# Loads moved across the seams of a graph layer, linear attention and expert kernel: attention weights into the first pass, first rows and expert weights into the last neighbour pass

## The chip, the cores and the metric

The kernel runs on one core of one Trainium2 chip. A core has five engines with instruction streams of their own: TensorE (PE, matrix products), VectorE (DVE), ScalarE (ACT), GpSimd (POOL) and SyncE (SP), which here only issues transfers. They meet by semaphores. The metric is the device time of one execution in microseconds (us); the kernel before takes 2698.27 us, median of 3 runs (2696.89 to 2700.09).

## The reference

x has 10,000 rows of 512 values. There are 2,500 edges (src, dst), dst drawn so that low rows get more. With `_layernorm` over the row:

```python
xn = _layernorm(x, axis=-1)
x = x + gnn(xn, src, dst) + mix(xn)
x = x + ffn(_layernorm(x))

# gnn, three layers: deg = number of edges into a row, at least 1
h_neigh = segment_sum(h[src], dst) / deg
rst = relu(h @ W_self[l] + h_neigh @ W_neigh[l] + b[l])
h = rst / max(norm(rst), 1e-12)

# mix: 8 heads of 64, z = gamma * (xn @ W + b) + beta for q and k, v = xn @ Wv + bv
phi(z) = (((z @ G1) * (z @ G2)) / 8) ** 2
out = phi_q @ (phi_k.T @ v) / (phi_q @ sum(phi_k) + 1e-6);  out @ Wp + bp

# ffn: 8 experts of width 32, softmax gate, the best two
out = sum over e of (gelu(x @ W1[e] + b1[e]) @ W2[e] + b2[e]) * score[e]
```

## The kernel before

Rows go in 80 tiles of 125, and 20 groups of four tiles. A product in single precision is made of three products of halves `hi` and `lo`, `three` (L86). The work is a chain of stages.

**First pass, "a"** (L210): layer norm; k and q projections and their sketches; the self product of layer 0; the sum of `phi_k` times xn in four accumulators `acc`; and the sorting of the edges by destination, whose results go to DRAM (`edges_sorted`, `dst_sorted`). `phi_q` goes to DRAM, and a copy of x plus bp to `xb` (`copy_rows`, L320, and GpSimd's accumulating transfer, L379). SyncE issues all loads and stores in the order of its program; the last group is written out apart from the loop.

**Chain, "n"** (L1119) is one block with six parts one after another on each engine: `attention_matrix`, then neighbours 0, layer 1, neighbours 1, layer 2, neighbours 2. Each engine runs through its six parts with no barrier between them; only semaphores hold it.

- `attention_matrix` (L989) makes one 512x512 matrix M from `acc`, Wv, bv, `ksum` and Wp, so that the last pass needs `phi_q @ M`. Its `sync` (L1011) issues, in order: `cols` (the sorted edges, 2,500 pieces of four words), Wv, Wp, bv, `after` (the destinations shifted by one, 2,500 single words), `drow` (all destinations, copied to each of 128 partitions), and the weights W_neigh[0]. It ends by splitting M into `m_hi` (ScalarE, L1032) and `m_lo` (VectorE, L1093). VectorE also works out `rows`, the row into which each edge's sum is added.
- `neighbours` (L715) runs over 20 tiles of 125 sorted edges. GpSimd gathers the source rows (L746), eight tiles ahead at the start, and later adds results into `kept_p` (L756). ScalarE and VectorE split the gathered rows. VectorE compares destinations (L840, L841) into `same` and `first_run`, for which it needs `drow`; TensorE sums the rows of one destination (L803) and multiplies with W_neigh (L811). The first part is held by `Start` (L1104 to L1113): TensorE waits for the split weights, VectorE for all of `drow` and for `rows`.
- `layer` (L857) runs over the 80 tiles: ReLU and norm of the last result, transpose, self product; it stores h (`h_out`) and the product (`p_out`).

**Last pass, "d"** (L1182) has memory and semaphores of its own, behind a barrier. It reads three row streams, `pin` (`kept_p`), `qin` (`phi_q`) and `xin` (`xb`), forms x2, normalises it, gates, and runs the experts. SyncE's order is written out at L1257 to L1270: first group of `pin`, `qin`, `xin`, then, once GpSimd has zeroed three buffers (L1297 to L1299), the expert weights in small pieces (W1 in eight loads, each run 32 words long), and only then the second group of rows. The steps of the engines begin at s = -6; GpSimd's `weighted` (L1353) of a tile runs four steps ahead, its norm (L1320) two, `xh` (L1346) one. At s = 0 the expert weights are centred (`hidden_weights`, L1427 and L1509), at s = 2 W2 is split.

## Time and profile before

| what | value |
|---|---|
| timed runs | 2698.27 us median, 2696.89 to 2700.09 |
| profiled execution | 2690.34 us, its span from first to last instruction 2688.8 us |
| TensorE busy | 2507.1 us, 93% of the span |
| VectorE, ScalarE, GpSimd busy | 61%, 42%, 47% |
| granted TensorE clock, mean | 0.970 |
| transfers | 375.39 MB, mean 140 GB/s |
| first pass | until 1185 us |
| chain of six parts | 1192 to 2044 us |
| last pass | from 2055 us |

The page cuts the span into 40 slices and gives TensorE a 9 for nearly all of them; the few others lie in the first slice, at 18 and 19, between the parts of the chain and at slice 31, where the last pass begins. Those stretches are what the rows below look at. In a timeline a row gives the start, the duration, the engine, the line, and the tiles written and read; a bracket gives how long the engine had been idle and whose work ended that. For SyncE's queue (SPq) a duration is that of the issue and not of the transfer: a transfer lands later, and is seen where an engine is released by it.

### The profile page before, as it was taken

What the parts mean: (1) busy time and instruction counts of PE and PEld (TensorE: products, weight loads), DVE (VectorE), ACT (ScalarE), POOL (GpSimd) and SP (SyncE); (2) the same over time, 40 slices, a digit from 0 to 9 for tenths busy, and PEclk for the clock granted to TensorE, in tenths of its full rate; (3) what the DMA queues carried; (4) which work ended last, traced back from release to release, by engine and by line L of the source; (5) the groups of instructions that cost most, each with busy time, mean ns of one, the idle gap of its engine ahead of it and who ended that gap; (6) DMA issues with size and microseconds to landing.
All of it is one profiled execution on the core that took longest, in us unless ns stands there. A gap on an engine that the chain in (4) does not pass through costs nothing. (4 is left out here: it accounts for less than half of the span.)

```text
span 2688.8 us, 46949 instructions
## 1 busy us (share of the span) xinstructions
PE 2507.1 (93%) x13266; PEld 2108.3 (78%) x13266; DVE 1631.7 (61%) x3868; ACT 1126.7 (42%) x2237; POOL 1268.7 (47%) x1681
## 2 busy tenths in 40 slices
PE   5999999999999999967799999799995899999997
PEld 4888888888888888856588878588874788888886
DVE  4555455555455555435555557455663798899896
ACT  2323223323223323223344435344443777777773
POOL 2545344445344444434422247222274767767772
PEclk9999999999999999988899999899997899999999
DMA  6433444333444334455577776677766344444441
GB/s 164 103 93 99 133 113 106 100 92 104 137 103 107 98 92 116 113 96 124 111 242 238 239 220 106 204 241 236 237 139 124 117 131 148 144 136 145 141 143 54
DMA packets 180049, 375.39 MB, mean 140 GB/s; under 512 B 84456, under 2 KB 84584, under 8 KB 176896
## 3 DMA queue, kind: packets, MB, share of 16 engines
q1 hardware_dynamic: 107968, 322.79, 39.4%
q0 software_dynamic: 72000, 51.68, 11.7%
q8 instruction: 33, 0.54, 0.1%
q14 instruction: 48, 0.39, 0.1%
HBM read 174.24 MB, written 220.21 MB: 147 GB/s over the span
## 5 line engine op out<-in xcount | busy, mean ns | idle before, releaser
L572 DVE SCALAR_TENSOR_TENSOR a_ztl<-a_ring,a_zb,a_zth 128x500 fp32r<-128x500 f32 x160 | 116.1, 736 | 349.4 <-ACT a_zth L485 349.4
L88 PE MATMUL n_pp<-w_self_h,n_hth 128*125 128x512 f32 x640 | 266.6, 417 | 0.9 <-DVE n_htl L927 0.9
L90 PE MATMUL a_ring<-a_xth,a_w_lo 128*128 128x500 f32 x640 | 254.5, 398 | 0.0
L89 PE MATMUL n_pp<-w_self_l,n_hth 128*125 128x512 f32 x640 | 253.9, 397 | 0.0
L88 PE MATMUL a_ring<-a_xth,a_w_hi 128*128 128x500 f32 x640 | 249.8, 390 | 4.3 <-issue 4.3
L90 PE MATMUL n_pp<-w_self_h,n_htl 128*125 128x512 f32 x640 | 253.1, 396 | 0.0
L507 ACT ACTIVATE a_gz<-a_ring 125x256 f32<-125x256 f32 x320 | 122.4, 382 | 304.3 <-PE a_ring L90 304.3
L89 PE MATMUL a_ring<-a_xtl,a_w_hi 128*128 128x500 f32 x640 | 249.5, 390 | 0.0
L932 DVE TENSOR_TENSOR n_shared<-n_pp,bias 125x512 f32<-125x512 f32 x160 | 110.7, 692 | 214.2 <-PE n_pp L90 214.2
L943 ACT ACTIVATE n_shared<-n_shared,n_rnorm 125x512 f32<-125x512 f32 x160 | 115.7, 723 | 258.6 <-POOL n_rnorm L908 258.6
L906 POOL TENSOR_SCALAR n_floor<-n_ss 125x1 f32<-125x1 f32 x160 | 37.9, 237 | 390.6 <-DVE n_shared L919 390.6
L485 ACT ACTIVATE a_zth<-a_ring,a_zb 128x500 fp32r<-128x500 f32 x160 | 106.2, 676 | 229.3 <-PE a_ring L90 229.3
L88 PE MATMUL a_ring<-a_g_hi,a_zth 128*125 128x256 f32 x640 | 182.1, 285 | 8.8 <-DVE a_pout L540 6.5
L584 DVE TENSOR_TENSOR a_half<-a_ring,a_gz 125x256 f32<-125x256 f32 x320 | 135.6, 424 | 86.0 <-ACT a_gz L507 80.9
L90 PE MATMUL a_ring<-a_g_hi,a_ztl 128*125 128x256 f32 x640 | 179.9, 281 | 0.0
L89 PE MATMUL a_ring<-a_g_lo,a_zth 128*125 128x256 f32 x640 | 179.7, 281 | 0.0
L756 POOL DMA_INDIRECT kept_p<-n_shared,rows x60 | 124.6, 2077 | 70.4 <-ACT n_shared L787 60.4
L360 POOL TENSOR_SCALAR a_var<-a_mv 125x4 f32<-125x4 f32 x20 | 4.8, 238 | 303.2 <-DVE a_mv L552 303.2
L89 PEld LDWEIGHTS a_ring<-a_xtl,a_w_hi 128*128 128x128 f32 x640 | 121.6, 190 | 27.5
L90 PEld LDWEIGHTS n_pp<-w_self_h,n_htl 128*125 128x125 f32 x640 | 119.5, 187 | 30.1
L88 PEld LDWEIGHTS a_ring<-a_xth,a_w_hi 128*128 128x128 f32 x640 | 120.8, 189 | 27.8 <-issue 4.6
L90 PEld LDWEIGHTS a_ring<-a_xth,a_w_lo 128*128 128x128 f32 x640 | 121.0, 189 | 24.4
(239 smaller groups left out, 7675.1 us busy)
## 6 DMA issues: line engine op xcount, KB each, us to landing
n_shared<-kept_p SPq DMA_DIRECT2D x80, 448.0 KB
kept_h<-n_shared SPq DMA_DIRECT2D x80, 448.0 KB
kept_p<-n_shared SPq DMA_DIRECT2D x80, 448.0 KB
kept_xb<-in_x SPq DMA_DIRECT2D x20, 1000.0 KB, 6.3
kept_xb<-bp POOLq DMA_DIRECT2D x20, 1000.0 KB, 23.1
a_x<-in_x SPq DMA_DIRECT2D x20, 896.0 KB
kept_h<-a_xn SPq DMA_DIRECT2D x40, 448.0 KB
kept_p<-a_pout SPq DMA_DIRECT2D x40, 448.0 KB
```

The costliest lines, as they stand in the source:

```text
L88: pe.matmul(out, a_hi, b_hi, start=first, stop=False)
L89: pe.matmul(out, a_hi, b_lo, start=False, stop=False)
L90: return pe.matmul(out, a_lo, b_hi, start=False, stop=last)
L360: pool.tensor_scalar(var[:, :], mv[:, :, 1], LN_EPS, None, ALU.add).then_inc(var_done, 1)
L485: act.activation(zt[0][:, m, :], ring[m][:, 0:GT], ACT.Identity, bias=zb[:, i, m:m + 1]).then_inc(done, 1)
L507: act.activation(gz[:, b, :].rearrange("p (a r) -> p a r", a=2), ring[n][0:PT, :].rearrange("p (a m r) -> p a m r", a=2, m=2)[:, :, 0, :], ...
L572: dve.scalar_tensor_tensor(zt[1][:, m, :], ring[m][:, 0:GT], zb[:, i, m:m + 1], zt[0][:, m, :].bitcast(F32), ALU.add, ALU.subtract).then_i ...
L584: dve.tensor_tensor(half[:, j % 2, b * 2 * P:(b + 1) * 2 * P].rearrange("p (a r) -> p a r", a=2), ring[n][0:PT, :].rearrange("p (a m r) -> ...
L756: pool.indirect_dma_start(out=k.ps[l][:, :], in_offset=None, in_=z[:, q, :], compute_op=ALU.add, out_offset=bass.IndirectOffsetOnAxis(ap=k ...
L906: pool.tensor_scalar(floor[:, jn:jn + 1], ss[:, jn:jn + 1], NORM_EPS2, None, ALU.max).then_inc(floor_done, 1)
L932: dve.tensor_tensor(pout[:, j, :], pp[j % 2][0:PT, :], k.bias[0:PT, l, :], ALU.add).then_inc(p_done, 1)
L943: act.activation(h[:, jn, :], pin[:, jn, :], ACT.Relu, scale=rnorm[:, jn:jn + 1]).then_inc(h_done, 1)
```

## The change

Three groups of edits.

In the first pass Wk, W_self and Wq are now loaded into the kept buffers `k.wv` and `k.wp`, and in the last group, when these are split, Wv, Wp and bv are loaded there, ahead of that group's `copy_rows`. `attention_matrix` no longer loads them. It loads 502 columns of `drow` first, then `after`, then W_neigh[0], and then four parts of 500 columns. VectorE waits for the first part at the start and for the others at its fifth tile (`row_there`). `m_hi` and `m_lo` are no longer made in `attention_matrix` but at steps 4 to 7 of neighbours 0.

In the last neighbour pass SyncE, once all of h is stored, loads the last pass's first group of `qin` and `xin` and the expert weights (`load_last`). The buffers are kept across the barrier: `qin`, `xin`, `pin`, `res` in `k.shared`, the weights in `k.wv` and `k.wp`. GpSimd zeroes two of them ahead of the gathers.

The last pass loads `pin` only; its GpSimd zeroes `sh` at s = -3, behind the second `weighted`, instead of at its head. Its waits for the first group of `qin` and `xin` and for the weights are gone.

```diff
@@ first pass, SyncE
             def body(g):
+                if is_last(g):
+
+                    sp.wait_ge(wt.lo_done, 3)
+                    sp.dma_start(k.wv[:, :, :], arg["L0_mix_Wv"].rearrange("(c p) n -> p c n", p=P)).then_inc(next_in, 16)
+                    sp.dma_start(k.wp[:, :, :], arg["L0_mix_Wp"].rearrange("(c p) n -> p c n", p=P)).then_inc(next_in, 16)
+                    sp.dma_start(k.bv[:, :], arg["L0_mix_bv"].rearrange("(c p) -> p c", p=P)).then_inc(next_in, 16)
                 copy_rows(g)
@@ neighbours, ScalarE and VectorE
+            if l == 0 and J <= s < J + C:
+                start.split_hi(act, s - J)
...
+            if l == 0 and J <= s < J + C:
+                start.split_lo(dve, s - J)
             m, q = s + 2, j % 2
+            if l == 0 and m == J:
+                start.row_there(dve)
@@ attention_matrix
+    first = GT + 2
     def sync(sp):
         sp.dma_start(cols[:, :, :], k.edges_sorted.rearrange("(t p) c -> p t c", p=PT)).then_inc(cols_in, 16)
-        sp.dma_start(wv[:, :, :], arg["L0_mix_Wv"].rearrange("(c p) n -> p c n", p=P)).then_inc(loaded, 16)
-        sp.dma_start(wp[:, :, :], arg["L0_mix_Wp"].rearrange("(c p) n -> p c n", p=P)).then_inc(loaded, 16)
-        sp.dma_start(bv[:, :], arg["L0_mix_bv"].rearrange("(c p) -> p c", p=P)).then_inc(loaded, 16)
+        sp.dma_start(k.drow[:, 0:first], k.dst_sorted[0:first, :].rearrange("e o -> o e").partition_broadcast(P)).then_inc(row_first, 16)
         sp.dma_start(after[:, :], k.dst_sorted[1:E + 1, :].rearrange("(t p) o -> p (t o)", p=PT)).then_inc(after_in, 16)
-        sp.dma_start(k.drow[:, :], k.dst_sorted.rearrange("e o -> o e").partition_broadcast(P)).then_inc(row_in, 16)
         ahead.load(sp)
+        for i in range(1, T // J):
+            part = slice(i * GT + 2, (i + 1) * GT + 2)
+            sp.dma_start(k.drow[:, part], k.dst_sorted[part, :].rearrange("e o -> o e").partition_broadcast(P)).then_inc(row_in, 16)
...
-            act.wait_ge(m_done, c + 1)
-            act.activation(m_hi[:, c, :], mf[:, c, :], ACT.Copy).then_inc(hi_done, 1)
...
-        for c in range(C):
-            dve.wait_ge(hi_done, c + 1)
-            dve.tensor_tensor(m_lo[:, c, :], mf[:, c, :], m_hi[:, c, :].bitcast(F32), ALU.subtract).then_inc(lo_done, 1)
@@ chain
+        def load_last(sp):
+
+            for i in range(2):
+                load_pair(sp, k.qin, k.phi_q, 0, 2 * i, last_in)
+                load_pair(sp, k.xin, k.xb, 0, 2 * i, last_in)
+            sp.wait_ge(last_zero, 2)
+            sp.dma_start(k.w1_raw[:, :, FE:FG], arg["L0_ffn_Wg"].rearrange("(c p) e -> p c e", p=P)).then_inc(last_in, 16)
+            for e in range(NE):
+                sp.dma_start(k.w1_raw[:, :, e * HE:(e + 1) * HE], arg["L0_ffn_W1"][e].rearrange("(c p) f -> p c f", p=P)).then_inc(last_in, 16)
...
             l2.sync(sp)
+            l2.rows_ready(sp)
+            load_last(sp)
             z2.sync(sp)
+            sp.wait_ge(last_in, 16 * (4 + 4 + NE + 2 + 4))
...
             l2.gpsimd(pool)
+            pool.memset(k.w2_raw[:, FE // P, :], 0.0).then_inc(last_zero, 1)
+            pool.memset(k.b1_raw[:, :], 0.0).then_inc(last_zero, 1)
             z2.gpsimd(pool)
@@ last pass, SyncE
             for i in range(2):
                 load_pair(sp, pin, k.ps[2], 0, 2 * i, p_in[i])
-                load_pair(sp, qin, k.phi_q, 0, 2 * i, q_in[i])
-                load_pair(sp, xin, k.xb, 0, 2 * i, x_in[i])
-            sp.wait_ge(zeroed, 3)
-            sp.dma_start(w1_raw[:, :, FE:FG], arg["L0_ffn_Wg"].rearrange("(c p) e -> p c e", p=P)).then_inc(w_in, 16)
-            for e in range(NE):
-                sp.dma_start(w1_raw[:, :, e * HE:(e + 1) * HE], arg["L0_ffn_W1"][e].rearrange("(c p) f -> p c f", p=P)).then_inc(w_in, 16)
...
@@ last pass, GpSimd
-            pool.memset(w2_raw[:, HC, :], 0.0).then_inc(zeroed, 1)
-            pool.memset(b1_raw[:, :], 0.0).then_inc(zeroed, 1)
-            pool.memset(sh[:, :, :], 0.0).then_inc(zeroed, 1)
...
+                if isinstance(s, int) and s == -3:
+                    pool.memset(sh[:, :, :], 0.0).then_inc(zeroed, 1)
```

The first place is SyncE's queue at the start of the chain. This is the order before, with `n_m_cols` the sorted edges and `n_w_raw` the buffer that W_neigh lands in:

```order
L1012 DMA n_m_cols<-kept_edges_sorted 125x20x4
L1013 DMA n_shared<-in_L_mix_Wv 128x4x512
L1014 DMA n_shared<-in_L_mix_Wp 128x4x512
L1015 DMA n_m_bv<-in_L_mix_bv 128x4x1
L1016 DMA n_m_after<-kept_dst_sorted 125x20x1
L1017 DMA drow<-kept_dst_sorted 128x2502
L164 DMA n_w_raw<-in_L_gnn_W_neigh 128x4x512
L164 DMA n_w_raw<-in_L_gnn_W_self 128x4x512
```

And now, in the same place:

```order
L1028 DMA n_m_cols<-kept_edges_sorted 125x20x4
L1029 DMA drow<-kept_dst_sorted 128x502
L1030 DMA n_m_after<-kept_dst_sorted 125x20x1
L164 DMA n_w_raw<-in_L_gnn_W_neigh 128x4x512
L1034 DMA drow<-kept_dst_sorted 128x500 x4
L164 DMA n_w_raw<-in_L_gnn_W_self 128x4x512
```

Three loads have left, a part of `drow` has come ahead of `after`, and the rest of it stands behind W_neigh.

The second place is the same queue at the head of the last pass. Before, the expert weights (`in_L_ffn_...`) stood between the first and the second group of rows:

```order
L107 DMA d_xin<-kept_xb 112x1024
L107 DMA d_xin<-kept_xb 13x1024
L1263 DMA d_w_raw<-in_L_ffn_Wg 128x4x8
L1265 DMA d_w_raw<-in_L_ffn_W 128x4x32 x8
L1266 DMA d_b_raw<-in_L_ffn_b 128x256
L1268 DMA d_w_raw<-in_L_ffn_W 128x2x512
L1270 DMA d_w_raw<-in_L_ffn_b 8x512 x3
L107 DMA d_qin<-kept_phi_q 112x1024
L107 DMA d_qin<-kept_phi_q 13x1024
```

And now, from the end of `load_last` over the branch into the last pass, with `shared` the kept buffer of the rows and `wp` that of W2 and b1:

```order
L1166 DMA wp<-in_L_ffn_b 128x256
L1168 DMA wp<-in_L_ffn_W 128x2x512
L1170 DMA wp<-in_L_ffn_b 8x512 x3
L128 UNCONDITIONAL_BRANCH
L1294 UNCONDITIONAL_BRANCH
L107 DMA shared<-kept_p 112x1024
L107 DMA shared<-kept_p 13x1024
L107 DMA shared<-kept_p 112x1024
L107 DMA shared<-kept_p 13x1024
L107 DMA shared<-kept_phi_q 112x1024
L107 DMA shared<-kept_phi_q 13x1024
L107 DMA shared<-kept_p 112x1024
```

The weights are issued ahead of the branch into the last pass, and there four loads of `pin` are followed at once by the second group of `qin`.

The third place is ScalarE at the end of `attention_matrix` and the first steps of neighbours 0. Before, with `w_neigh_h` the first half of W_neigh and `n_shared` the copies of M:

```order
L168 ACTIVATE w_neigh_h<-n_w_raw 128x2048
L1030 ACTIVATE n_shared<-n_pt 128x512
L1032 ACTIVATE m_hi<-n_shared 128x512
L1030 ACTIVATE n_shared<-n_pt 128x512
L1032 ACTIVATE m_hi<-n_shared 128x512
L1030 ACTIVATE n_shared<-n_pp 128x512
L1032 ACTIVATE m_hi<-n_shared 128x512
L1030 ACTIVATE n_shared<-n_pp 128x512
L1032 ACTIVATE m_hi<-n_shared 128x512
L773 ACTIVATE n_splith<-n_got 125x512 x2
L781 ACTIVATE n_aggsh<-n_agg 128x504
```

And now:

```order
L168 ACTIVATE w_neigh_h<-n_w_raw 128x2048
L1046 ACTIVATE shared<-n_pt 128x512 x2
L1046 ACTIVATE shared<-n_pp 128x512 x2
L785 ACTIVATE n_splith<-n_got 125x512 x2
L795 ACTIVATE n_aggsh<-n_agg 128x504
L785 ACTIVATE n_splith<-n_got 125x512
L795 ACTIVATE n_aggsh<-n_agg 128x504
```

The four `m_hi` are gone from between the copies of M; each now stands once behind a `n_splith`, from the fifth step on, and the matching `m_lo` on VectorE stand between the sums `n_agg` and the split of the next tile.

The prediction also speaks of VectorE in such a step. This is the first of them now; before, the same rows stood there without `m_lo`:

```order
L862 TENSOR_TENSOR n_aggsl<-n_agg,n_aggsh 128x504
L841 SCALAR_TENSOR_TENSOR n_agg<-n_first_run,n_agg,acc 128x126 x4
L1126 TENSOR_TENSOR m_lo<-shared,m_hi 128x512
L854 TENSOR_TENSOR n_splitl<-n_got,n_splith 125x512
L858 TENSOR_SCALAR n_same<-drow,dst 125x126
L859 TENSOR_SCALAR n_first_run<-drow 128x126
L862 TENSOR_TENSOR n_aggsl<-n_agg,n_aggsh 128x504
```

`m_lo` has come in ahead of the two operations, `n_splitl` and `n_same`, that the next sum of TensorE waits for.

## Rows read from the trace of the kernel before

**Rows 1.** Table of stretches: us, busy us and count by engine, clock, DMA share, GB/s.

```profile
1196.00:1209.00 13.00, 2.56 (x13) 2.16 (x11) 3.19 (x9) 0.00 (x0) 9.93 (x8) 0.63 1.06 240
...
1236.00:1300.00 64.00, 61.55 (x318) 52.28 (x319) 44.34 (x131) 28.54 (x47) 40.66 (x23) 0.92 0.52 89
```

**Rows 2.** Timeline of SyncE's queue, seam one: start, us, queue, line, out<-in, count.

```profile
1191.96 0.27 SPq L1012 DMA_DIRECT2D n_m_cols<-kept_edges_sorted  x1
1192.28 3.25 SPq L1013 DMA_DIRECT2D n_shared<-in_L_mix_Wv  x1
...
1196.67 0.79 SPq L1016 DMA_DIRECT2D n_m_after<-kept_dst_sorted  x1
1197.50 20.02 SPq L1017 DMA_DIRECT2D drow<-kept_dst_sorted  x1
1217.56 0.44 SPq L164 DMA_DIRECT2D n_w_raw<-in_L_gnn_W_neigh  x1
```

**Rows 3.** Timeline of TensorE, seam one; in brackets idle before and what ended it.

```profile
1209.68 3.78 PE L1047 MATMUL n_pt<-n_shared 128*128 128x128 f32 x16 [11.12 <-DMA n_m_bv<-in_L_mix_bv]
...
1221.99 3.78 PE L1051 MATMUL n_pt<-n_shared,n_m_kv 128*128 128x512 f32 x4 [5.52 <-DVE n_m_kv L1087]
1225.56 2.17 PE L1051 MATMUL n_pp<-n_shared,n_m_kv 128*128 128x512 f32 x4
1236.44 0.45 PE L803 MATMUL acc<-n_same,n_splith 125*128 125x126 f32 x1 [8.71 <-DVE n_same L840]
```

**Rows 4.** Timeline of VectorE, seam one.

```profile
1198.38 1.28 DVE L1066 COPY n_shared<-n_pp 128x512 f32<-128x512 f32 x2
1218.44 0.18 DVE L1069 TENSOR_TENSOR n_m_inner<-n_m_cols,n_m_after 125x20 f32<-125x20 f32 x1 [18.79 <-DMA n_m_after<-kept_dst_sorted]
...
1219.94 0.98 DVE L1087 TENSOR_TENSOR n_m_kv<-n_pt,n_m_outer 64x64 f32<-64x64 f32 x4
```

**Rows 5.** Timeline of ScalarE, seam one.

```profile
1227.51 1.91 ACT L168 ACTIVATE w_neigh_h<-n_w_raw 128x2048 fp32r<-128x2048 f32 x1 [33.47 <-DMA n_w_raw<-in_L_gnn_W_neigh]
...
1233.38 0.63 ACT L1032 ACTIVATE m_hi<-n_shared 128x512 fp32r<-128x512 f32 x1
```

**Rows 6.** Timeline of GpSimd, last group of the first pass.

```profile
1140.12 2.18 POOL L379 DMA_DIRECT2D kept_xb<-bp  x1 [9.99 <-DMA kept_xb<-in_x]
1154.18 0.61 POOL L385 CAST a_phh<-a_phk 125x512 fp32r<-125x512 f32 x1 [11.88 <-ACT a_phk L500]
```

**Rows 7.** Timeline of SyncE's queue, end of the third layer's matrix pass.

```profile
1953.33 6.77 SPq L112 DMA_DIRECT2D kept_p<-n_shared  x4
```

**Rows 8.** Timeline of ScalarE, last neighbour pass.

```profile
1960.05 0.63 ACT L773 ACTIVATE n_splith<-n_got 125x512 fp32r<-125x512 f32 x1 [6.48 <-DMA n_got<-kept_h,src]
...
1971.90 0.62 ACT L773 ACTIVATE n_splith<-n_got 125x512 fp32r<-125x512 f32 x1
```

**Rows 9.** Timeline of GpSimd, head of the last pass.

```profile
2055.59 2.66 POOL L1299 MEMSET d_sh<- 125x3072 f32 x1
...
2063.15 2.48 POOL L1353 TENSOR_TENSOR d_weighted<-d_qin,ksum 125x512 f32<-125x512 f32 x2 [4.76 <-DMA d_qin<-kept_phi_q]
...
2069.18 1.26 POOL L1353 TENSOR_TENSOR d_weighted<-d_qin,ksum 125x512 f32<-125x512 f32 x1 [2.25 <-DMA d_qin<-kept_phi_q]
...
2082.02 1.27 POOL L1353 TENSOR_TENSOR d_weighted<-d_qin,ksum 125x512 f32<-125x512 f32 x1 [5.40 <-DMA d_qin<-kept_phi_q]
```

**Rows 10.** Timeline of ScalarE, head of the last pass.

```profile
2059.56 0.63 ACT L1478 ACTIVATE d_pos<-d_pin 125x512 f32<-125x512 f32 x1 [18.29 <-DMA d_pin<-kept_p]
...
2065.24 0.30 ACT L1491 ACTIVATE d_den_eps<-d_den,d_eps 125x8 f32<-125x8 f32 x1 [4.29 <-DVE d_den L1590]
...
2084.53 0.72 ACT L1441 ACTIVATE d_junk<-d_x,d_nmean 125x512 f32<-125x512 f32 x1 [2.21 <-POOL d_nmean L1314]
```

**Rows 11.** Timeline of VectorE, head of the last pass.

```profile
2077.49 0.69 DVE L1624 SCALAR_TENSOR_TENSOR d_x<-d_b_mix,d_xh 125x512 f32<-125x512 f32 x1 [1.39 <-PE d_b_mix L90]
```

**Rows 12.** Timeline of SyncE's queue, head of the last pass.

```profile
2061.23 11.74 SPq L1265 DMA_DIRECT2D d_w_raw<-in_L_ffn_W  x8
```

82 lines of the change are left out of this document (48 added, 34 removed).

## The prediction, made before the changed kernel had run

> **What bounds the kernel now.** I read the table of stretches first, since TensorE is busy for 93% of the span and the question is where the other 7% lies. The reader is to see there that the seam between the first pass and the first neighbour pass is nearly empty for TensorE: from 1196 to 1209 it works 2.56 of 13 us while the DMA engines are full (share 1.06, 240 GB/s), and from 1236 on it is busy for 61.55 of 64 us [rows 1]. Then SyncE's queue through the seam, in order of time, since the engines wait for loads. The issue of `drow` takes 20.02 us because it stands behind `after`, 2,500 single words; the load of W_neigh is behind it and goes out at 1217.56 only. Wv is held in the same way, 3.25 us, behind `cols`, also 2,500 pieces, when nothing else is moving [rows 2]. Then TensorE, VectorE and ScalarE in order of time, with what ended each wait in brackets: TensorE stood 11.12 us for the loads that end with `bv` and 8.71 us for VectorE, VectorE 18.79 us for the shifted list of destinations `after`, ScalarE 33.47 us for the weights of the neighbour product [rows 3 to 5]. The second place is the head of the last pass: ScalarE begins at 2059.56 when `pin` is there, GpSimd only at 2063.15 when `qin` is, and GpSimd stands another 5.40 us for a load until 2082.02 [rows 9, 10].
>
> **Seam one, part by part.** Wv, Wp and bv leave the seam (2 MB and a bit), `drow` is cut to 502 of its 2,502 columns for the start, and W_neigh goes out ahead of the other 2,000. SyncE starts at 1191.96 as before. `drow`'s first part is held 3.25 us behind `cols` as Wv was, so `after` goes out at about 1195.5.
> What `after` then needs I bound from both sides: 3.25 us, as `cols` alone, or 20.02 us, as before. In between lies a piece of the same trace: TensorE was released by `bv` at 1209.68 and `after` was off the queue at 1217.5, so 8 us with the gathers in the way. I take 8, plus 1.2 us for the 257 KB of `drow` ahead of it at 240 GB/s [rows 1]: 1204.7.
> W_neigh goes out then. Before, it landed 9.9 us after its issue (1217.56 to 1227.51) [rows 2, 5], with 1.25 MB of `drow` ahead of it; 1 MB alone at 240 GB/s and 1 to 2 us of latency is 5.5 to 6. I take 7.5, between: 1212.2.
> From its landing to TensorE's first product it was 1236.44 - 1227.51 = 8.93 us [rows 3, 5]. Four conversions `m_hi` of 0.63 us stood in it (one is in [rows 5]) and move into the neighbour pass, so 6.4 us are left: 1218.6.
> The other branch must not be later. The copies of the transposed matrix end at 1199.66 [rows 4]. The kv products took 6.8 us (two groups of 16, the first 3.78 us [rows 3], the second a little less): 1206.5. VectorE needs 1.5 us from `after` to its first kv addition (1218.44 to 1219.94 [rows 4]) and 2 us for those, so 1208.2. The last products took 5.74 us (1221.99 to 1227.73 [rows 3]): 1214, then copy, split and compare, about 2.5 us: 1216.5. So the two branches end within 2 us of each other, and the first is the later: TensorE starts near 1218.6 instead of 1236.44. **Gain 18 us** (11 to 20: at 11 `after` needs 15 us, at 20 the branch through TensorE sets the start).
> The four `m_hi` and `m_lo` now stand in steps 4 to 7 of the neighbour pass. VectorE has 44.34 busy of 64 us there [rows 1], 1.1 us free in a step of 3.69, and the addition is 0.69 us; but it stands ahead of the split and the compare that TensorE waits for, so I charge 0.25 us a step: **1 us** (0 to 2.8, that is 4 x 0.69). The other four parts of `drow`, 1 MB, go out right behind W_neigh and have until step 2, some 9 us after the start: hidden; if not, VectorE waits at its fifth tile.
>
> **What the early loads cost in the first pass.** They stand ahead of the last group's copy of x on SyncE's queue. GpSimd stood 9.99 us for that copy and issued the accumulation at 1140.12; its next work began at 1154.18 after 11.88 us of idleness [rows 6]. 2.1 MB at 240 GB/s are 8.7 us: the copy would come at 1149, the issue end at 1151. Nothing lost; beyond 3 us more it would delay `phk`, which has several us of its own ahead of the accumulation. The Trainium skill ("DMA: Bandwidth & Descriptors", on queues and completion order) says that each DMA engine consumes one ring's descriptors in order; by it the copy is behind the weights in full, which is the 8.7 us I take. No row here shows it.
>
> **The last neighbour pass.** After its last stores SyncE (free at 1960.10 [rows 7]) now issues 2 MB of `qin` and `xin` and 1.2 MB of expert weights. The first gather was there by 1960.05 [rows 8], before these loads begin; at 1971.90 ScalarE takes the fourth with no wait, and the steps are 3.69 us apart. If gathers get half of 240 GB/s each takes 2.1 us against a 1.5 us issue, so the fourth is there by 1966. **0.5 us** (0 to 25). GpSimd's two memsets (0.53 and 0.32 us before) fall in its idle time ahead of the gathers. Here a rule speaks against the change: the same page's specifications say that pieces below 512 B make the DMA do a read-modify-write, and the weights of the experts come in pieces of 128 B; eight such loads held SyncE 11.74 us before [rows 12]. The page also says that an engine takes turns between the queues packet by packet, by which the gathers keep their share. The first alone would put up to 11.7 us here, the second none of it.
>
> **Seam two.** The last pass begins at the same distance from the end of the scatters: its `pin` is loaded as before, first in the queue, so ScalarE starts as far into the pass as before. What goes is GpSimd's wait for `qin` and the zeroing in front of it. The 2.66 us zeroing of `sh`, which ran from 2055.59, moves behind the second product [rows 9]; with two products of 1.24 us ahead of it, it would end at 2060.3, before the first norm is wanted at 2061.0, after ScalarE's first two operations of the tile. With `den` ready early, ScalarE's `den_eps`, which follows its squares in order, comes at 2061 instead of 2065.24 [rows 10]: 4.2 us. Two tiles later it is 5.7, since GpSimd's third product waited 2.25 us more, for the second pair of `qin` [rows 9], and that wait goes too; less what its moved zeroing and order give back. So `x2` of the first tile comes at 2071.8, not 2077.49 [rows 11]. The centring of the expert weights follows it at once in both. Then GpSimd's fifth product waited until 2082.02 for a load that SyncE could issue only after the expert weights [rows 9, 12]; the mean of the first tile was behind it, and ScalarE's variance began at 2084.53, 2.2 us after `w1h` [rows 10]. Now SyncE is free, and ScalarE goes on when `w1h` is through, 2082.3 - 5.7 = 2076.6: 7.9 us. VectorE waits for the end of that chain one tile on, so most of it counts. **Gain 7 us** (5 to 9).
>
> **Sum.** 18 - 1 - 0.5 + 7 = 23.5 us. Against the profiled execution (2690.34 us, span 2688.8) that makes 2666.8. The three timed runs have a median of 2698.27, 7.9 us more; a shift of two seams does not scale, so the same 23.5 us give **2674.8 us**.
>
> **The rivals.**
> *The gathers hold the short pieces* (12%). `after` shares its DMA engines with eight gathers, and it needs 20 us as before. W_neigh goes out at 1216.7, lands at 1222.2, the start is 1228.6: gain 7.8, in all 7.8 + 5.5 = 13.3, 2685.0 us. For it: the DMA share of 1.06 in that stretch. Against: half of those bytes were Wv and Wp.
> *Most of it is hidden or handed back* (5%). `pin` could turn out to gate the whole head of the last pass, and the start of the neighbour pass to be held by `drow`'s later parts. Gain up to 5 us, 2693 to 2698.
> *Slower: the loads on SyncE's queue starve the gathers* (3%). If gathers moved only when that queue is empty, the last neighbour pass would stand for 3.2 MB at 240 GB/s, 13.3 us, and 11.7 us of short pieces, together 25 us, from its third tile on; in seam one the gathers would come last and the gain be that of the first rival. 25 - 13.3 = 11.7 us slower, 2710 us. It decides from about 13 us of standing. Against it: in the first seam eight gathers and 2 MB of loads were moved at once and nothing waited for a gather there. The page's rule of taking turns is against it as well.
> *Forecast* (80%): 2668 to 2683 us, from gains of 15.5 to 30.
>
> **How the numbers follow.** What a measurement of this kernel can tell from no change is 0.2%, 5.4 us. Forecast and first rival lie beyond it: 92%, and of the second a little: 0.92 faster, 0.05 within, 0.03 slower. The range is 2664 to 2685: at the top it reaches the first rival, at the bottom it takes in half of the 7.9 us by which the profiled execution lies below the timed ones.
>
> **What would show it.** Right: TensorE's first product of the neighbour pass near 1218, W_neigh issued at 1203 to 1206; the first product of GpSimd in the last pass within 1 us of its start; no wait of ScalarE for `n_got` beyond the one there is in the last neighbour pass. Wrong in size: `drow` or W_neigh issued past 1210. Wrong in kind: GpSimd waiting for `kept_xb` past 1154, or gaps of TensorE between 1960 and 2000.

## The result, and the profile of the changed kernel

| | before | changed |
|---|---|---|
| timed runs, same chip | 2699.18 us median (2696.89 to 2701.41, 4 runs) | 2668.56 us median (2667.32 to 2670.40, 4 runs) |
| profiled execution | 2690.34 us, span 2688.8 | 2668.20 us, span 2666.6 |
| mean granted TensorE clock | 0.970 | 0.974 |

The changed kernel is 30.6 us faster: ratio 0.9887, 95% interval 0.9870 to 0.9904. Between the two profiled executions the difference is 22.1 us. Both numbers have to be explained, the 22 by the stages of the trace and the other 8.5 by what differs between executions of one kernel.

SyncE's queue in seam one of the changed kernel (start, us, queue, line, out<-in, count), which answers to [rows 2]:

```profile
1193.43 0.28 SPq L1028 DMA_DIRECT2D n_m_cols<-kept_edges_sorted  x1
1193.76 3.32 SPq L1029 DMA_DIRECT2D drow<-kept_dst_sorted  x1
1197.13 0.32 SPq L1030 DMA_DIRECT2D n_m_after<-kept_dst_sorted  x1
1197.49 4.04 SPq L164 DMA_DIRECT2D n_w_raw<-in_L_gnn_W_neigh  x1
1201.57 2.56 SPq L1034 DMA_DIRECT2D drow<-kept_dst_sorted  x4
```

The issue behind `after` is held 4.04 us, where it was 20.02, so W_neigh is off the queue at 1201.5 and not at 1218. The stage starts 1.5 us later than before (1193.43 against 1191.96): the edge scatters of the first pass are already 1.0 us later in the first group, so most of it was lost before any moved load, and over all profiles of this document the start lies anywhere between 1191.7 and 1193.9, whatever the kernel. From here on I count from the first row of this queue, called the start of the chain.

The engines in the same stretch, in the order TensorE, VectorE, ScalarE (a bracket is idle time and what ended it). They answer to [rows 3 to 5]:

```profile
1201.25 2.05 PE L1060 MATMUL n_pt<-shared,wv 128*128 128x128 f32 x16 [1.31 <-DVE shared L1079]
1203.13 1.95 PE L1060 MATMUL n_pp<-shared,wv 128*128 128x128 f32 x16
1209.07 2.97 PE L1064 MATMUL n_pt<-wp,shared 128*128 128x512 f32 x4 [3.98 <-DVE shared L1099]
1211.82 2.64 PE L1064 MATMUL n_pp<-wp,shared 128*128 128x512 f32 x4
1216.88 0.44 PE L817 MATMUL acc<-n_same,n_splith 125*128 125x126 f32 x1 [2.42 <-DVE n_same L858]
```

TensorE's wait of 11.12 us for `bv` is gone. The two groups of kv products take 3.8 us where they took 6.8. A table of stretches for these products, of the kernel before and then of the changed one (columns as in [rows 1]), shows a different clock:

```profile
1209.68:1216.50 6.82, 6.79 (x32) 6.60 (x32) 0.00 (x0) 0.00 (x0) 0.00 (x0) 0.54 0.69 140
```

```profile
1201.25:1205.10 3.85, 3.83 (x32) 3.64 (x32) 0.00 (x0) 0.00 (x0) 2.93 (x4) 1.00 0.88 195
```

The granted clock was 0.54 there, nearly the lower level of 1.2 GHz, after TensorE had stood 11.12 us; now it is 1.00, the level of 2.4 GHz, after 1.31 us. This is not a settled gain of the change: `outer_first`, below, has the same loads and a wait of 1.12 us, and its row reads

```profile
1201.11:1206.46 5.35, 5.35 (x32) 5.16 (x32) 2.06 (x10) 0.00 (x0) 4.13 (x5) 0.70 0.88 232
```

Over the profiles the products take 3.84 us at 1.00 (five kernels) or 5.33 to 5.54 us at 0.68 to 0.71 (four) behind a wait of 1.0 to 1.3 us, and 5.4 to 6.8 us at 0.54 to 0.69 (four profiles) behind one of 10.5 to 11.2 us. `xh_narrow`, whose seam is that of the changed kernel, is among the 0.69. In the changed kernel the products of M, which follow, ran at 0.68 (5.39 us); where the kv products had 0.68 to 0.71, those of M had 1.00 (3.70 us). What is left is the 3.98 us in front of the products of M. ScalarE:

```profile
1210.34 1.91 ACT L168 ACTIVATE w_neigh_h<-n_w_raw 128x2048 fp32r<-128x2048 f32 x1 [14.82 <-DMA n_w_raw<-in_L_gnn_W_neigh]
```

W_neigh is there 16.9 us behind the start of the chain (35.6 before). TensorE's first neighbour product comes at 1216.88 instead of 1236.44, 23.45 us behind the start of the chain instead of 44.48: a gain of 21.0 us. Two more profiles with this same seam, `seam1_only` and `xh_narrow`, have 22.8 and 22.55, so differences below 1 us in this number are no more than the spread between executions.

The head of the last pass. GpSimd, ScalarE and VectorE of the changed kernel, which answer to [rows 9 to 11]; the pass begins at 2035.55 (2054.86 before):

```profile
2035.90 2.48 POOL L1375 TENSOR_TENSOR d_weighted<-shared,ksum 125x512 f32<-125x512 f32 x2 [0.15 <-POOL d_expert_i L1324]
2038.32 2.66 POOL L1377 MEMSET d_sh<- 125x3072 f32 x1
2042.41 0.23 POOL L1342 TENSOR_SCALAR d_floor<-d_ss 125x1 f32<-125x1 f32 x1 [1.43 <-ACT d_pos L1504]
```

```profile
2040.83 0.63 ACT L1502 ACTIVATE d_pos<-shared 125x512 f32<-125x512 f32 x1 [19.03 <-DMA shared<-kept_p]
...
2042.11 0.28 ACT L1515 ACTIVATE d_den_eps<-d_den,d_eps 125x8 f32<-125x8 f32 x1
...
2057.47 1.09 ACT L1452 ACTIVATE d_w1h<-wv 128x1056 fp32r<-128x1056 f32 x1 [4.24 <-DVE wv L1537]
2058.46 0.71 ACT L1463 ACTIVATE d_junk<-d_x,d_nmean 125x512 f32<-125x512 f32 x1
```

```profile
2053.93 0.69 DVE L1648 SCALAR_TENSOR_TENSOR d_x<-d_b_mix,d_xh 125x512 f32<-125x512 f32 x1 [2.16 <-PE d_b_mix L90]
```

GpSimd's first product is 0.35 us into the pass, where it was 8.3 us in. The moved zeroing of `sh` ends 1.43 us before the first norm is asked for. `den_eps` comes 6.56 us into the pass (10.38 before), the first tile's `x2` 18.38 (22.63), its variance `junk` 22.91 (29.67).

The whole difference of the two profiled executions by stage, each from the start of one row to that of another:

| stretch | before | changed | gain |
|---|---|---|---|
| start to the chain | 1191.96 | 1193.43 | -1.5 |
| chain to first product of neighbours 0 | 44.48 | 23.45 | 21.0 |
| from there to the first norm of layer 1 | 97.39 | 98.15 | -0.8 |
| from there to the last pass (layers 1, 2, neighbours 1, 2) | 721.03 | 720.52 | 0.5 |
| last pass to the fifth tile's `rden` | 36.55 | 29.53 | 7.0 |
| fifth to last tile's `rden` | 543.64 | 545.66 | -2.0 |
| rest of the span | 53.7 | 55.9 | -2.2 |

The last neighbour pass, now with 3.2 MB of loads beside its gathers, takes 80.45 us from ScalarE's first split to its last copy (80.54 before). SyncE's eight loads of W1 in it, and GpSimd at the end of the first pass, which answers to [rows 6]:

```profile
1947.92 22.30 SPq L1165 DMA_DIRECT2D wv<-in_L_ffn_W  x8
```

```profile
1146.27 2.18 POOL L387 DMA_DIRECT2D kept_xb<-bp  x1 [14.80 <-DMA kept_xb<-in_x]
1155.50 0.60 POOL L393 CAST a_phh<-a_phk 125x512 fp32r<-125x512 f32 x1 [7.05 <-ACT a_phk L508]
```

### The profile page after: what moved, and what is told of

It reads as the page before. It is cut to its first block and busy times, and to the rows that moved or that the text cites. A ratio compares the mean times of both kernels' runs of the same rounds, so it can differ in the third digit from the quotient of the medians.

```text
span 2666.6 us, 46949 instructions
## 1 busy us (share of the span) xinstructions
PE 2506.2 (94%) x13266; PEld 2105.8 (79%) x13266; DVE 1635.4 (61%) x3868; ACT 1124.5 (42%) x2237; POOL 1268.1 (48%) x1681
## 5 line engine op out<-in xcount | busy, mean ns | idle before, releaser
L950 DVE TENSOR_TENSOR shared<-n_pp,bias 125x512 f32<-125x512 f32 x160 | 110.7, 692 | 213.8 <-PE n_pp L90 213.8
L961 ACT ACTIVATE shared<-shared,n_rnorm 125x512 f32<-125x512 f32 x160 | 115.8, 724 | 259.6 <-POOL n_rnorm L926 259.6
L768 POOL DMA_INDIRECT kept_p<-shared,rows x60 | 124.0, 2066 | 60.3 <-ACT shared L801 50.5
L89 PEld LDWEIGHTS a_ring<-a_xtl,a_w_hi 128*128 128x128 f32 x640 | 121.4, 190 | 27.5
```

The source lines that it names most:

```text
L89: pe.matmul(out, a_hi, b_lo, start=False, stop=False)
L768: pool.indirect_dma_start(out=k.ps[l][:, :], in_offset=None, in_=z[:, q, :], compute_op=ALU.add, out_offset=bass.IndirectOffsetOnAxis(ap=k ...
L950: dve.tensor_tensor(pout[:, j, :], pp[j % 2][0:PT, :], k.bias[0:PT, l, :], ALU.add).then_inc(p_done, 1)
L961: act.activation(h[:, jn, :], pin[:, jn, :], ACT.Relu, scale=rnorm[:, jn:jn + 1]).then_inc(h_done, 1)
```

## Experiments

My theory was that the two seams' gains simply add: some 21 us in seam one, which come from taking the 2 MB of Wv and Wp from ahead of `after`, and 7 us in the head of the last pass. Rivals were that one half of seam one does it all, and that the rest of the last pass hands the head's gain back or amplifies it.

**The two seams apart.** `seam1_only` leaves `load_last` out:

```diff
-            l2.rows_ready(sp)
-            load_last(sp)
             z2.sync(sp)
@@ last pass: its own loads of qin, xin and the expert weights, zeroing at its head, as before
```

> Seam one as changed (early weights, cut drow, m split moved), last pass loads its own rows and weights as before. Theory (the gains of the seams add, and the last neighbour pass gives and takes nothing): first product of neighbours 0 some 23.5 us behind the start of the chain as in the changed kernel (44.5 before), the pass up to the last pass about 19.3 us shorter than before, and the head of the last pass as before: ScalarE's den_eps 10.4 us behind the last pass's first issue, junk of the first tile 29.7 us behind it. Time 7 us above the changed kernel, about 19 to 20 us below before (ratio to before 0.993). Rival (the last pass gains nothing on its own, because its rows of TensorE hand the head's gain back): time equal to the changed kernel within 2 us.

Measured: 2670.15 us, 28.2 below before (ratio 0.9902, 0.9887 to 0.9917). `seam2_only` keeps `load_last` alone, with the seam of before:

> Only the loads of the last pass are early (in the last neighbour pass); seam one as before. Theory: 44.5 us from the start of the chain to the first product of neighbours 0 as before; den_eps of the last pass 6.6 us behind its first issue instead of 10.4, junk of the first tile 22.9 instead of 29.7; the last neighbour pass 79.8 us long as before; time 7 us below before (ratio 0.9974), possibly 5 to 9. Rival (the early loads cost the last neighbour pass what the head of the last pass gains): the neighbour pass over 2 us longer, time within 2 us of before. Second rival (the rest of the last pass amplifies the head's gain, since the first group's lead carries on): 10 us or more below before.

Measured: 2685.82 us, 12.5 below before (ratio 0.9958, 0.9944 to 0.9973). The landmarks agree with the theory: 22.8 us and 44.4 us to the first neighbour product, `den_eps` 10.09 and 5.48 us into the last pass, `junk` 28.7 and 20.9. ScalarE, first in `seam1_only`, then in `seam2_only`:

```profile
2046.39 0.30 ACT L1527 ACTIVATE d_den_eps<-d_den,d_eps 125x8 f32<-125x8 f32 x1 [3.70 <-DVE d_den L1626]
```

```profile
2063.45 0.63 ACT L1497 ACTIVATE d_pos<-shared 125x512 f32<-125x512 f32 x1 [18.12 <-DMA shared<-kept_p]
...
2064.74 0.28 ACT L1510 ACTIVATE d_den_eps<-d_den,d_eps 125x8 f32<-125x8 f32 x1
```

With its own loads ScalarE stands 3.70 us for `den`; with the early ones it does not. From the start of the chain to the fifth `rden` of the last pass the two gain 21.4 and 6.2 us, together 27.6, and the changed kernel gains 27.8: in these stages the gains add.

But the times don't agree. Both kernels are 6 to 7 us faster against before than these stages say, and together they would be 40.6 us, where the change with both has 30.6. Both miss the expectation of the time, and by the time alone two rivals' signs came: `seam1_only` is within 2 us of the changed kernel, and `seam2_only` is more than 10 us below before. Their mechanisms are not borne out, since the head of the last pass gains in the one kernel and not in the other, as the theory had it. In the profiles the excess lies between the fifth and the last `rden`: 6.8 and 5.1 us less than before in the two kernels, 2.0 us more in the changed one. It is taken up below.

**The two halves of seam one.** `early_w_only` loads Wv, Wp and bv in the first pass and leaves the rest of the seam in its old order (the halves of M in `attention_matrix`, the last pass with its own loads, as before):

```diff
         sp.dma_start(cols[:, :, :], ...).then_inc(cols_in, 16)
-        sp.dma_start(k.drow[:, 0:first], ...).then_inc(row_first, 16)
         sp.dma_start(after[:, :], ...).then_inc(after_in, 16)
+        sp.dma_start(k.drow[:, :], ...).then_inc(row_first, 16)
         ahead.load(sp)
-        for i in range(1, T // J):
...
```

> Seam one with one edit alone: Wv, Wp and bv loaded in the first pass; drow is whole again, behind `after` and ahead of W_neigh; m split in attention_matrix; last pass as before. Theory (what made the short pieces of `after` slow was the 2 MB ahead of them): drow's issue is held some 4 to 5 us, not 20.02; W_neigh goes out near 9 to 10 us behind the start of the chain, has 1.25 MB of drow ahead of it and lands some 10 us later; TensorE's first neighbour product 28 to 31 us behind the start of the chain instead of 44.5 (23.5 in the changed kernel). Gain 13 to 16 us of seam one. Rival (the order and the cut of drow do it): W_neigh out at 24 us or later, gain below 4 us.

`drow_only` has the other half, with Wv, Wp and bv between `cols` and the first part of `drow`:

> Seam one with the other edit alone: first part of drow ahead of `after`, W_neigh ahead of the other four parts; Wv, Wp and bv stay in the seam, behind the sorted edges; m split in attention_matrix; last pass as before. Theory: `after` is still behind 2 MB and the next issue held some 20 us, W_neigh goes out at 25 to 27 us behind the start of the chain, and gains only what the 1.25 MB of drow cost ahead of it: lands 3 to 5 us earlier; gain 3 to 5 us. Rival (the order does it): W_neigh out before 15 us, gain over 10 us.

Measured: 2681.46 us (ratio 0.9935, 0.9917 to 0.9953) and 2684.39 us (0.9944, 0.9926 to 0.9962). SyncE's queue in `early_w_only`, then in `drow_only`:

```profile
1194.15 3.27 SPq L1025 DMA_DIRECT2D n_m_after<-kept_dst_sorted  x1
1197.46 3.23 SPq L1026 DMA_DIRECT2D drow<-kept_dst_sorted  x1
1200.73 0.44 SPq L164 DMA_DIRECT2D n_w_raw<-in_L_gnn_W_neigh  x1
```

```profile
1197.37 1.09 SPq L1022 DMA_DIRECT2D drow<-kept_dst_sorted  x1
1198.50 0.34 SPq L1023 DMA_DIRECT2D n_m_after<-kept_dst_sorted  x1
1198.88 19.81 SPq L164 DMA_DIRECT2D n_w_raw<-in_L_gnn_W_neigh  x1
```

Without 2 MB ahead of it the issue behind `after` is held 3.23 us; with them 19.81, whatever stands next in the queue. The first neighbour product comes at 31.3 and 40.2 us: gains of 13.2 and 4.3 us, both in the expected ranges. Two steps inside `early_w_only` were off and nearly cancelled: W_neigh was off the queue 7.4 us behind the start of the chain, not 9 to 10, and landed 15 us later, not 10. The early weights are the larger part and neither half does it alone. The times say less here: they lie 16.8 and 13.9 us below before, in `drow_only` 8 us more than its stages give, with four runs that range from 2679.70 to 2690.90. With the moved halves of M (2.4 us, next) the parts sum to 19.8 of the 21.0.

**The halves of M.** `m_back` makes them in `attention_matrix` again:

```diff
             act.activation(mf[:, c, :], bank[c][:, :], ACT.Copy).then_inc(m_done, 1)
+            split_hi(act, c)
@@ neighbours 0
-            if l == 0 and J <= s < J + C:
-                start.split_hi(act, s - J)
```

> The changed kernel with one edit undone: the halves m_hi and m_lo are made in attention_matrix again, between the copies of M, not at steps 4 to 7 of neighbours 0. Theory: the start is set by the last product M and by ScalarE behind it, so the halves delay TensorE's first neighbour product by 0.6 to 2.5 us (24 to 26 us behind the start of the chain, 23.5 without), and the neighbour pass gets back 0.8 us (97.4 from its first product to the first norm of layer 1, 98.15 without); net 0 to 2 us slower than the changed kernel. Rival (the move is for nothing or a loss): start unchanged within 0.3 us, so 0.8 us faster.

Measured: first product 25.84 us behind the start of the chain (23.45 without), neighbour pass to the first norm 97.71 (98.15). So the move gives 2.4 us, and 3.3 against the earliest start with the same seam. The 0.4 us that it would cost is not shown: that stretch takes 97.4 to 98.2 us in the profiles with the move and 96.4 to 98.5 in those without. The timed median, 2666.17 us (ratio 0.9887, 0.9866 to 0.9908), is no slower than the changed kernel's; 2 us can't be told from the times. VectorE's `m_lo` went back in the same way as ScalarE's `m_hi`.

**What holds the start now.** `outer_first` only turns VectorE's order:

```diff
-        dve.wait_ge(after_in, 16)
-        dve.tensor_tensor(inner[:, :], cols[:, :, 1], after[:, :], ALU.is_equal).then_inc(edge_step, 1)
         for c in range(C):
             dve.tensor_scalar(outer[:, c, :], ...)
         for c in range(C):
             dve.wait_ge(kv_full, c + 1)
             ...
                 dve.tensor_tensor(kv[one, c, one], bank[c][one, one], outer[one, c, one], ALU.add).then_inc(kv_done, 1)
+        dve.wait_ge(after_in, 16)
+        dve.tensor_tensor(inner[:, :], cols[:, :, 1], after[:, :], ALU.is_equal).then_inc(edge_step, 1)
```

> The changed kernel with VectorE's order turned: outer and the additions to kv come ahead of the wait for `after` (inner, is_last, target, row behind them). Theory: TensorE stood 3.98 us in front of the M products only because the kv additions were queued behind that wait; they now come right behind the kv products, M starts 2 us earlier, near 13.6 us behind the start of the chain instead of 15.6, and the first neighbour product 1 us earlier (22.4 instead of 23.5), where the weights W_neigh, landing 16.9 us behind the start, become the later branch. Rival (W_neigh's landing sets the start already): start unchanged within 0.3 us.

Measured: 2657.10 us (ratio 0.9854, 0.9829 to 0.9879). TensorE in `outer_first`:

```profile
1204.51 1.95 PE L1060 MATMUL n_pp<-shared,wv 128*128 128x128 f32 x16
1207.03 1.98 PE L1064 MATMUL n_pt<-wp,shared 128*128 128x512 f32 x4 [0.57 <-DVE shared L1090]
```

The wait in front of M is 0.57 us instead of 3.98, and M starts 13.65 us behind the start of the chain, as expected, although the kv products ran at 0.70 and took 1.5 us longer than in the changed kernel. The first neighbour product is at 21.95, 1.5 us earlier than in the changed kernel and 0.6 to 0.8 earlier than in the other two profiles of its seam; the theory's 1 us lies between. The time is some 9 us lower by the ratios, whose intervals overlap; most of that is not from here. In front of the first neighbour product ScalarE now works without a gap from the landing of W_neigh (16.0 us) on.

`weights_second` then moves W_neigh up in the queue:

```diff
         sp.dma_start(cols[:, :, :], ...).then_inc(cols_in, 16)
+        ahead.load(sp)
         sp.dma_start(k.drow[:, 0:first], ...).then_inc(row_first, 16)
         sp.dma_start(after[:, :], ...).then_inc(after_in, 16)
-        ahead.load(sp)
```

> outer_first, and W_neigh is issued second in SyncE's queue, behind the sorted edges and ahead of the first part of drow and of `after`. Theory: W_neigh has nothing of `after`'s 2,500 words ahead of it and lands 11 us behind the start of the chain instead of 16.9; `after` comes 1 to 5 us later (13 to 17 us behind the start), which now holds only VectorE's rows; the first neighbour product 20 to 21.5 us behind the start of the chain instead of 23.5, and 2 to 3 us come off the time. Rival (1 MB ahead makes the short pieces slow, as 2 MB did): `after` lands 20 us or more behind the start, VectorE reaches the first compare only then, and the start is 24 us or later: slower than the changed kernel by 1 us or more.

Measured: 2663.44 us (ratio 0.9881, 0.9858 to 0.9904). The rival came true in the start; the time does not show it. W_neigh lands 8.8 us behind the start of the chain, but with its 1 MB ahead of them the 2,500 words of `after` are slow, and the issue behind them is held 10.14 us. VectorE and TensorE in `weights_second`:

```profile
1203.67 0.47 DVE L1090 TENSOR_TENSOR shared<-n_pp,shared 64x64 f32<-64x64 f32 x2 [0.42 <-PE n_pp L1060]
1211.96 0.19 DVE L1092 TENSOR_TENSOR n_m_inner<-n_m_cols,n_m_after 125x20 f32<-125x20 f32 x1 [7.82 <-DMA n_m_after<-kept_dst_sorted]
```

```profile
1216.99 0.44 PE L817 MATMUL acc<-n_same,n_splith 125*128 125x126 f32 x1 [9.10 <-DVE n_same L858]
```

VectorE stands 7.82 us for `after`, and TensorE 9.10 us for VectorE: the start is at 24.9 us, 2.9 later than in `outer_first`. My expectation of 13 to 17 us for `after` was too low; it is 19.9.

So the wait has to leave VectorE's path. `rows_late` is `weights_second` with that block (the wait for `after`, `inner`, `is_last`, `shift`, `target`, `row` and `rows`) moved behind the second tile's compare:

```diff
@@ neighbours, VectorE, end of a step
+            if l == 0 and s == -1:
+                start.rows_late(dve)
@@ attention_matrix
     def at_vector(dve):
         dve.wait_ge(row_first, 16)
-        dve.wait_ge(edge_step, 9)
+        dve.wait_ge(edge_step, 4)
```

> weights_second with VectorE's wait for `after`, and rows behind it, moved from attention_matrix to the end of step -1 of neighbours 0, so that nothing of the start hangs on the 2,500 words. Theory (in weights_second the start was held by that wait alone, 19.9 us behind the start of the chain; W_neigh was split by then): the start is now set by the last product M, ScalarE's copies and first split (16.9 us behind the start of the chain there) and VectorE's split and compare, 17.5 to 19 us, instead of 24.9 in weights_second and 21.95 in outer_first; VectorE then stands up to 2 us for `after` behind its second tile. Time 2 to 4 us below outer_first's by the stages. Rival (the first part of drow is held by the 1 MB as `after` is): VectorE's first compare waits for drow until 20 us or later, start 21 us or later, nothing gained on outer_first.

`rows_late_w3` makes the same move in `outer_first`, where W_neigh is behind `after`:

> outer_first (W_neigh behind `after`) with the same move of `rows` to the end of step -1 of neighbours 0. Theory: here `after` (11.7 us) comes ahead of W_neigh (16 us behind the start of the chain), so the wait for it holds nothing; the start is unchanged, 21.5 to 22.3 us behind the start of the chain. Rival: moving five small operations out of VectorE's way is worth 0.7 us or more (start 21.2 us or earlier).

This set ran on another chip, with before at 2687.98 us, some 11 us less than in the others, so that here the ratios are to be compared: `rows_late` 2646.88 us (ratio 0.9846, 0.9830 to 0.9861) and `rows_late_w3` 2652.95 us (0.9862, 0.9844 to 0.9881). VectorE, then ScalarE, then TensorE in `rows_late`:

```profile
1204.22 2.29 DVE L172 SCALAR_TENSOR_TENSOR w_neigh_l<-n_w_raw,w_neigh_h 128x2048 fp32r<-128x2048 f32 x1
...
1214.08 0.18 DVE L1122 TENSOR_TENSOR n_m_inner<-n_m_cols,n_m_after 125x20 f32<-125x20 f32 x1
```

```profile
1200.73 1.91 ACT L168 ACTIVATE w_neigh_h<-n_w_raw 128x2048 fp32r<-128x2048 f32 x1 [6.53 <-DMA n_w_raw<-in_L_gnn_W_neigh]
1205.40 0.60 ACT L1049 ACTIVATE shared<-n_pt 128x512 f32<-128x512 f32 x1 [2.76 <-PE n_pt L1067]
```

```profile
1210.35 0.30 PE L818 MATMUL acc<-n_same,n_splith 125*128 125x126 f32 x1 [2.41 <-DVE n_same L859]
```

The first product is 18.2 us behind the start of the chain (17.5 to 19 expected), 5.2 us earlier than in the changed kernel; VectorE finds `after` landed when it comes to it. ScalarE now waits for the products of M, which set the start. In `rows_late_w3` the start is 22.45, and W_neigh landed at 16.5: half a microsecond behind `outer_first`, just above the 21.5 to 22.3 expected and within the spread of one seam, so unchanged. So the same move is worth nothing in one order of the queue and, set against `weights_second`, 6.7 us in the other. Of all versions `rows_late` has the lowest ratio; its interval and that of the changed kernel (0.9870 to 0.9904) do not meet, but it overlaps with that of `outer_first`, over which only the 3.7 us at the start are shown.

**The 8 us outside the stages.** The kernel before once more, with a profile:

> The kernel before, unchanged, once more with a profile. Its profiled execution read for the prediction (2690.34 us) lay 4 to 11 us below its timed ones. Theory: the last pass runs in two rhythms that differ from execution to execution, told by VectorE's d_qn (889 ns on average in the quick one, 1,080 and more in the others); an execution near 2698 has its 8 us in the last pass, between the fifth tile's and the last tile's rden (551 us instead of 543.6), the stages before it agreeing within 2 us. Rival (the 8 us lie in the layers or the neighbour passes, or in the granted clock): the last pass as before within 2 us, and the start of the last pass 4 us or more behind 2054.9.

Measured: ten executions from 2692.24 to 2703.49 us, and a profiled one of 2695.68, 5.3 more than the one of the prediction. 2.0 us of it lie before the last pass and 4.6 between the fifth and the last `rden` (548.2 us against 543.6), less 1.2 in the head and at the end. So the larger part is in the last pass, though this was no execution of 2698 us, and the 8 us are not met in full. The mean of `d_qn` between 2150 and 2640 us is 1,064 ns here and was 889 ns. Single ones fall into two groups, 0.68 to 0.75 us and 1.56 to 1.85 us, nearly all of the latter at 1.8. Two of them on VectorE in the last pass of `outer_first`, and GpSimd beside the first:

```profile
2526.32 1.81 DVE L1607 TENSOR_TENSOR d_qn<-shared,d_rden 125x512 f32<-125x512 f32 x1
...
2534.24 0.69 DVE L1607 TENSOR_TENSOR d_qn<-shared,d_rden 125x512 f32<-125x512 f32 x1
```

```profile
2525.03 1.31 POOL L1368 TENSOR_TENSOR d_xh<-shared,d_h 125x512 f32<-125x512 f32 x1
2526.32 1.27 POOL L1375 TENSOR_TENSOR d_weighted<-shared,ksum 125x512 f32<-125x512 f32 x1
```

The long one begins together with `weighted` and outlasts it. It can go the other way round; VectorE and GpSimd in the changed kernel:

```profile
2529.77 0.68 DVE L1607 TENSOR_TENSOR d_qn<-shared,d_rden 125x512 f32<-125x512 f32 x1
```

```profile
2529.76 1.83 POOL L1375 TENSOR_TENSOR d_weighted<-shared,ksum 125x512 f32<-125x512 f32 x1
```

Here `d_qn` takes 0.68 us, and `weighted`, 1.27 elsewhere, takes 1.83: one of the two stands for the other. Running beside each other is not enough to make `d_qn` long, the start decides. VectorE and GpSimd in the changed kernel, where `d_qn` is first by 0.07 us:

```profile
2162.17 0.69 DVE L1607 TENSOR_TENSOR d_qn<-shared,d_rden 125x512 f32<-125x512 f32 x1
```

```profile
2162.24 1.77 POOL L1368 TENSOR_TENSOR d_xh<-shared,d_h 125x512 f32<-125x512 f32 x1
```

`xh`, otherwise 1.3 us, is the long one. Of the 64 `d_qn` of the changed kernel in that stretch 21 began 0.06 to 0.11 us ahead of `xh` and were all short. The 22 long ones began within 0.03 us of `xh` or `weighted`, or, once, 0.28 us behind. Four more began together with `weighted` and it was `weighted` that became long, and 17 met neither. Counted over those 490 us in each profile, beside the time from the fifth to the last `rden`:

| kernel | long `d_qn` | fifth to last `rden`, us |
|---|---|---|
| `rows_late` | 9 of 63 | 534.6 |
| `seam1_only` | 9 of 65 | 536.9 |
| `seam2_only` | 16 of 67 | 538.6 |
| `outer_first` | 10 of 64 | 540.3 |
| `weights_second` | 18 of 64 | 541.8 |
| before | 12 of 68 | 543.6 |
| `rows_late_w3` | 21 of 64 | 544.0 |
| `m_back` | 21 of 64 | 544.1 |
| changed | 22 of 64 | 545.7 |
| `early_w_only` | 23 of 66 | 546.6 |
| `drow_only` | 26 of 67 | 548.2 |
| before, second profile | 22 of 68 | 548.2 |

Kernels whose last pass has the same instructions differ by 11 us here, and one kernel differs from itself by 4.6. The two columns go together roughly, not strictly (`seam2_only` has 16 and 538.6, before 12 and 543.6). To see whether GpSimd's operations make the long ones, `xh_narrow` makes `xh` on 8 of its 512 columns from the third tile on, and so leaves out part of the kernel's work:

```diff
+                    cut = D if isinstance(s, int) and s <= 0 else 8
-                    pool.tensor_tensor(xh[:, jn % 2, :], xin[:, jn, :], h[:, jn % 2, :], ALU.add)
+                    pool.tensor_tensor(xh[:, jn % 2, 0:cut], xin[:, jn, 0:cut], h[:, jn % 2, 0:cut], ALU.add)
```

> The changed kernel with GpSimd's sum xh in the last pass made on 8 of 512 columns from the third tile on (the other columns keep what the first two tiles left: part of the work is left out). It asks what makes VectorE's d_qn last either 0.69 or 1.8 us. Theory (it is GpSimd's two-operand operations on 512 columns at the same time: the long ones all start while xh or weighted runs, and overlap both): with xh narrow only weighted is left to meet, and fewer than 5 of some 65 d_qn are long (22 in the changed kernel), their mean below 780 ns. Rival (the long ones come from VectorE's own inputs or from the loads): 15 or more stay long.

Its `d_qn` between 2150 and 2640 us, and those of `outer_first`:

```profile
L1608 DVE TENSOR_TENSOR d_qn<-shared,d_rden 125x512 f32<-125x512 f32 x63 | 45.9, 728 | 2.2
```

```profile
L1607 DVE TENSOR_TENSOR d_qn<-shared,d_rden 125x512 f32<-125x512 f32 x64 | 55.3, 865 | 2.2
```

Two long ones are left of 22, both while `weighted` runs, and the stretch takes 528.9 us, 16.8 less than in the changed kernel and 5.7 less than in `rows_late`, with this kernel run once. That GpSimd's two-operand operations on 512 columns stretch VectorE's `d_qn` by 1.1 us, when they are not behind it at the start, is shown. How much of the stretch's difference comes from that and how much from GpSimd's lighter step is not. The Trainium skill ("SBUF — State Buffer", on its two separate sides) states it as a rule: VectorE with two inputs from that memory and GpSimd contend for one pair of ports, which whoever starts first keeps for the whole instruction. The rows agree: an operation of 0.69 us that stood for all of one of 1.27 would last 1.96, and 1.81 and 1.83 are measured; and the start decides in both directions. Nor do these runs show what chooses the rhythm of an execution; it is not the changed kernel's edits alone, since kernels that have all of them show from 9 long ones (`rows_late`) to 22, and before itself 12 and 22.

This closes the account as far as it closes. The profile of before that the prediction used had 12 long ones. The timed executions of before are 6.6 to 11 us slower than it; if they look like the second profile, the change's gain of 22.1 us becomes 27.5. The last 3 us stay open. They are not the change's alone: in every changed kernel here the time fell by more than the stages from the start of the chain to the fifth `rden` did, by 2.8 us (the changed kernel) to 12.5 (`outer_first`), while the two profiles of before agree in these stages within 0.2 us.

## Why the prediction was right, step by step

- *`after` is drained 9.2 us after its issue (8, and 1.2 for `drow`, which at 240 GB/s are 1.1), 1204.7.* Measured 8.2, until 1205.35, of which 1.5 us are the later start of the chain. Right. But the 8 us were read as what `after` takes "with the gathers in the way", and it is the bytes ahead of it that decide: the issue behind it is held 3.2 us with nothing but the sorted edges ahead, 3.9 to 4.0 with 257 KB, 10.1 and 10.8 with 1.25 MB, 18.9 to 20.0 with 2 MB, the gathers being issued at the same time in all of them. That the gathers have no part in it is not shown: no run left them out, and in `early_w_only` only two of them had been issued when the hold ended.
- *W_neigh out at 1204.7, landed at 1212.2.* It was off the queue at 1201.5 and landed at 1210.34, from the start of the chain 3.3 us earlier than predicted. The term was mis-sized: I let the issue wait until `after` had landed; it was held 4.04 us, and off the queue 4.6 us earlier than that. The landing then took 8.8 us, not 7.5. The sign "W_neigh issued at 1203 to 1206" did not come.
- *The other branch ends at 1216.5.* Its products of kv were put at 6.8 us, their duration at 0.54 of the clock. In this execution they took 3.8 at 1.00, in others with the short wait up to 5.5, and no run shows what sets it. The branch still came within half a microsecond of the first: ScalarE waited 0.42 and 0.26 us for the last two products of M. The reason is TensorE's 3.98 us wait for VectorE, which stood for `after`; I had 1.7 (1206.5 to 1208.2).
- *Start at 1218.6, gain 18.* 1216.88 and 21.0. The range was 11 to 20; the term came out 1 us above it, by the two points above.
- *1 us for the halves of M in neighbours 0, and `drow`'s later parts hidden.* 0.8 in the changed kernel, 0.4 against `m_back`, both within the spread. The last part of `drow` landed 25.2 us behind the start of the chain, 15 us ahead of the fifth tile's compare.
- *Early loads in the first pass: nothing.* GpSimd waited 14.80 us for the copy of x instead of 9.99, until 1146.27 (1149 predicted), and its next work, at 1155.50, had 7.05 us to spare. Right. The Trainium skill ("DMA: Bandwidth & Descriptors", on queues and completion order) has a ring's descriptors consumed in order. The trace agrees in direction but not in full: the wait for the copy grew by 4.8 us, and 2.1 MB at 240 GB/s would be 8.7.
- *The last neighbour pass: 0.5 us (0 to 25).* Nothing: over the profiles the pass takes 80.2 to 82.0 us with the early loads and 80.3 to 82.8 without. SyncE's eight issues of W1 took 22.30 us there (11.74 in their old place), but the gathers did not wait for them. What the same page's specifications say of pieces below 512 B may be in those 22.30 us, which no run here separates; it did not make the pass longer.
- *Seam two: `den_eps` 4.2 us earlier, `x2` 5.7, `junk` 7.9, in all 7.* From the start of the pass: 3.8, 4.3, 6.8, and 7.0 at the fifth `rden`. Right in the sum, `x2` 1.4 us short.
- *23.5 us in all, and 2674.8.* The profiled executions differ by 22.1, and that this is so near has luck in it: the stages of the sum gave some 28, above all by the 3 us in seam one, and 1.5 us at the start and 4.2 behind the fifth `rden`, which the sum did not have, took the surplus back. The time came out 6.2 us lower, at 2668.56, since the 7.9 us between before's profiled execution and its median were carried over as if they belonged to any kernel. That is the step that was off: the changed kernel's own profiled execution, 2668.20, is at its median. Where the 7.9 us lie is shown in part: the second profile of before has 4.6 of its 5.3 us between the fifth and the last `rden`.

Of the rivals, the first would have had `after` take 20 us, where it took 8.2; the second would have left at most 5 us of gain; the third's stretch of the last neighbour pass by SyncE's loads, 25 us, was 0.
